# Expert and head mixing of a routed attention layer as block-diagonal matmuls, with the rows re-laid through DRAM

**Profile.** One profiled execution on the slowest core, in us unless ns is written; L12 is line 12 of the kernel. 1 busy time (PEld: TensorE's weight loads), 2 busy tenths in 40 slices (PEclk: granted clock), 3 DMA queues, 4 the chain that ended last, 5 costly groups with the idle time before them and its releaser, 6 DMA issues.

```text
span 2972.1 us, 40485 instructions
## 1 busy us (share of the span) xinstructions
PE 2639.7 (89%) x13861; PEld 2057.1 (69%) x13954; DVE 2481.2 (83%) x2699; ACT 1199.4 (40%) x3645; POOL 485.6 (16%) x486
## 2 busy tenths in 40 slices
PE   5668688999999998989999999989899999999988
PEld 4565566767767676767677676767677776777766
DVE  7956998898889898888988898988988888989821
ACT  3222233443435353534434353534444343535332
POOL 0000003030303021030303030210303030302020
PEclk7677696988979797979889797979798897979676
DMA  6550000000000000000000000000000000000000
GB/s 176 134 136 4 4 1 4 1 5 4 5 4 5 5 1 8 1 9 1 5 4 5 4 2 8 1 9 1 9 1 5 4 5 4 1 4 1 4 4 4
DMA packets 49737, 44.09 MB, mean 15 GB/s; under 512 B 27492, under 2 KB 44772, under 8 KB 49444
## 3 DMA queue, kind: packets, MB, share of 16 engines
q1 hardware_dynamic: 48228, 36.81, 4.8%
q10 hardware_dynamic: 1280, 4.20, 0.6%
HBM read 24.22 MB, written 18.09 MB: 14 GB/s over the span
## 4 chain that ended last, share of the span: by engine, by line
issue 36%; PE 34%; POOL 14%; DVE 11%; DMA 2%; ACT 1%; SPq 1%; DVEq 0%; POOLq 0%; ACTq 0%
PE bank L812 18%; POOL rg L1800 4%; PE bank L683 4%; PE bank L898 3%; DVE arena L1622 3%; POOL qk_pad L1822 2%; DVE negmax L1589 2%; PE bank L1017 2%; DVE arena L1612 2%; PE bank L760 2%; PE bank L1015 2%; DVE arena L1582 1%; POOL qk_pad L1824 1%; POOL rstd L1769 1%; POOL rqk L1760 1%
## 5 line engine op out<-in xcount | busy, mean ns | idle before, releaser
L1220 ACT ACTIVATE arena<-bank,negmax 128x256 f32<-128x256 f32 (+1 forms) x1024 | 448.8, 447 | 423.6 <-DVE negmax L1589 420.1
L683 PE MATMUL bank<-ident,arena 128*128 128x128 f32 x2470 | 441.9, 314 | 151.3 <-ACT arena L1226 45.6
L812 PE MATMUL bank<-arena 128*128 128x64 f32 (+2 forms) x3200 | 527.4, 303 | 46.8 <-DVE arena L1516 46.8
L683 PEld LDWEIGHTS bank<-ident,arena 128*128 128x128 f32 x2470 | 333.8, 161 | 320.8 <-issue 149.7
L812 PEld LDWEIGHTS bank<-arena 128*128 128x128 f32 x3200 | 487.2, 223 | 65.6 <-DVE arena L1516 47.0
L1622 DVE TENSOR_REDUCE arena<-arena 128x256 f32<-128x2048 f32 (+1 forms) x128 | 495.0, 3867 | 1.7
L1582 DVE TENSOR_REDUCE arena<-arena 128x256 f32<-128x2048 f32 x128 | 473.3, 3698 | 1.7
L1589 DVE TENSOR_REDUCE negmax<-bank 128x2 f32<-128x512 f32 x512 | 348.8, 684 | 56.9 <-PE bank L1017 50.9
L1226 ACT ACTIVATE arena<-bank 128x512 f32<-128x512 f32 (+1 forms) x512 | 281.1, 549 | 229.4 <-PE bank L683 229.2
L1769 POOL TENSOR_TENSOR rstd<-ve,minus_half 128x2 f32<-128x2 f32 x96 | 67.3, 705 | 1514.3 <-DVE ve L1482 1294.6
L1612 DVE TENSOR_TENSOR arena<-arena 128x2048 f32<-128x2048 f32 x128 | 293.9, 2296 | 4.5
(11 more groups left out here) (207 smaller groups left out, 3701.9 us busy)
## 6 DMA issues: line engine op xcount, KB each, us to landing
x0s<-arena ACTq DMA_DIRECT2D x16, 256.0 KB, 4.5
fc_fold<-arena SPq DMA_DIRECT2D x4, 1024.0 KB, 9.5
pj_fold<-arena SPq DMA_DIRECT2D x4, 1024.0 KB, 10.0
arena<-x0s SPq DMA_DIRECT2D x32, 128.0 KB, 2.4
out<-arena SPq DMA_DIRECT2D x16, 256.0 KB, 4.1
arena<-L_ffn_fc_mix SPq DMA_DIRECT2D x2, 1024.0 KB, 5.7
arena<-L_ffn_pj_mix SPq DMA_DIRECT2D x2, 1024.0 KB, 5.0
arena<-L_ffn_Wq SPq DMA_DIRECT2D x1, 1024.0 KB, 7.1
```

What stands on the lines that cost most here:

```text
L683: return pe.transpose(o, i, ident[0:k, 0:k])
L812: last = pe.matmul(o, lhs(i), rhs(i), start=(i == 0), stop=(i == n - 1))
L1220: last = act.activation(probs[place(p, n)][:, t, 0:widths[t]], S_BANKS[place(p, n)][:, t * T:t * T + widths[t]], ACT.Exp, bias=negmax[:, p ...
```

**Starting point.**

| what | value |
|---|---|
| median of the timed runs | 2958.97 us |
| span of the profiled execution | 2972.1 us |
| TensorE matmul busy | 2639.7 us (89%), 13861 instructions |
| TensorE weight load busy | 2057.1 us (69%) |
| VectorE busy | 2481.2 us (83%), 2699 instructions |
| ScalarE busy | 1199.4 us (40%) |
| GpSimd busy | 485.6 us (16%) |
| DMA | 44.09 MB; the engines idle after the setup but for 1 to 9 GB/s |

**Task.**

```python
B, T, DIM = (2, 512, 256)                 # here 16 sequences of 256 tokens
H, DH, E, K = (16, 64, 8, 2)
q = jnp.einsum('btc,hdc->bhtd', x, Wq)
k = jnp.einsum('btc,hdc->bhtd', x, Wk)
gate_v = jnp.einsum('btc,hec->bthe', x, Ws)
w, sel = jax.lax.top_k(gate_v, K)
mix_v = jnp.einsum('bthk,bthke->bthe', jax.nn.sigmoid(w), jax.nn.one_hot(sel, E))
proj_v = jnp.einsum('btc,edc->bted', x, Wv)
v = jnp.einsum('bthe,bted->bhtd', mix_v, proj_v)            # expert mixing
probs = jax.nn.softmax(jnp.einsum('bhid,bhjd->bhij', q * scale, k), axis=-1)
attn = jnp.einsum('bhij,bhjd->bihd', probs, v)
gate_o = jnp.einsum('btc,hec->bthe', x, Wd)
_, sel_o = jax.lax.top_k(gate_o, K)
mask_o = jax.nn.one_hot(sel_o, E).sum(axis=3)
res = jnp.einsum('bthe,bthd,efd->bthf', mask_o, attn, Wo)   # head mixing, then Wo
return res.sum(axis=2)
```

**Patch.** Rows of a token group are laid on the partitions, so that mixing becomes a matmul. For the experts: 16 tokens by 8 experts fill 128 partitions; for each half (8 tokens) a 64x128 block-diagonal matrix of the mixing weights (v_blk, one product on VectorE) multiplies the experts' rows. For the heads: 8 tokens by 16 heads fill 128 partitions, and a block-diagonal 0/1 matrix (o_blk) sums them by expert, which gives the transposed result at once, so that ye_turn goes. Five tensors go out to DRAM and come back re-laid: experts (512 KB), weights (128 KB), picks (128 KB), values (1 MB) and heads (1 MB) in every sequence. The softmax scale is applied in a_part, on VectorE instead of ScalarE. The slots are reordered. A shortened diff:

```diff
+TG = 8
+NG = T // TG
 BESIDE = [
-    ... (v_mul, v_sum, o_mul, o_sum pieces in 23 of 32 slots)
+    [(MIDDLE, "keep_h1"), (MIDDLE, "o_blk"), (FRONT, "x_turn"), (BACK, "keep_h3")],
+    [(FRONT, "qkv", 0, 0), (FRONT, "qkv", 0, 1)],
+    [(FRONT, "qkv", 1, 0), (FRONT, "qkv", 1, 1)],
+    [(FRONT, "squares"), (FRONT, "q_turn"), (LOAD, "load")],
+    [(FRONT, "kv_sum")],
+    [(FRONT, "out1")],
+    [(FRONT, "norm1"), (MIDDLE, "o_mix", 0)],
+    [(FRONT, "h1_turn"), (MIDDLE, "o_mix", 1), (MIDDLE, "out2", 0), (MIDDLE, "out2", 1)],
+    [(FRONT, "gates"), (FRONT, "v_proj", 0), (FRONT, "v_proj", 1), (FRONT, "v_ship"), (MIDDLE, "norm2")],
+    [(FRONT, "top", 0), (FRONT, "top", 1), (MIDDLE, "h2_turn"), (FRONT, "qk_proj", 0)],
+    [(FRONT, "top", 2), (FRONT, "top", 3), (FRONT, "mix_ship"), (MIDDLE, "lin_proj"), (FRONT, "qk_proj", 1)],
+    [(MIDDLE, "lin_scores"), (FRONT, "qk_proj", 2)],
+    [(MIDDLE, "lin_vals"), (FRONT, "qk_proj", 3)],
+    [(MIDDLE, "out3"), (FRONT, "v_blk", 0), (FRONT, "v_blk", 1)],
+    [(FRONT, "v_mix", 0), (FRONT, "v_back", 0), (MIDDLE, "norm3")],
+    [(FRONT, "v_mix", 1), (FRONT, "v_back", 1), (MIDDLE, "rms1"), (FRONT, "qk_proj", 4)],
+    [(MIDDLE, "scale1"), (FRONT, "qk_proj", 5)],
+    [(MIDDLE, "y_turn"), (FRONT, "qk_proj", 6)],
+    [(FRONT, "qk_proj", 7)],
+    [(BACK, "att_norm")],
+    [(BACK, "att_turn"), (MIDDLE, "gqa_proj")],
+    [(BACK, "out4")],
+    [(BACK, "rms2")],
+    [(BACK, "scale2")],
+    [(BACK, "y2_turn")],
+    [(MIDDLE, "qk_scale"), (MIDDLE, "rope")],
+    [(BACK, "fc", 0)],
+    [(BACK, "fc", 1)],
+    [(BACK, "fc", 2)],
     [(BACK, "fc", 3)],
+    [(BACK, "pj", 0)],
+    [(BACK, "pj", 1), (BACK, "norm4"), (BACK, "finish"), (MIDDLE, "rope_turn")],
 ]
 # SyncE (DMA)
+            by_group = lambda ap, d: ap.rearrange("(g t) (r d) -> (t r) g d", t=2 * TG if ap.shape[1] // d == E else TG, d=d)
+            def v_ship(p):
+                sp.wait_ge(g_done.sem, g_done.at(p, 1, ("v_proj", NT - 1)))
+                sp.dma_start(experts_d.rearrange("(t p) m -> p t m", p=P), v_exp[:]).then_inc(experts_out, 16)
+                sp.wait_ge(experts_out, p.sequence(16, 16))
+                sp.dma_start(experts, by_group(experts_d, DH)).then_inc(experts_in, 16)
+            def mix_ship(p):
+                sp.wait_ge(dve_step.sem, dve_step.at(p, 4, ("top", 3)))
+                sp.dma_start(mix_d.rearrange("(t p) m -> p t m", p=P), mix.rearrange("p t e h -> p t (e h)")).then_inc(mix_out, 16)
+                sp.dma_start(picks_d.rearrange("(t p) m -> p t m", p=P),
+                             picked[:, :, H:2 * H, :].rearrange("p t h e -> p t (h e)")).then_inc(picks_out, 16)
+                sp.wait_ge(mix_out, p.sequence(16, 16))
+                sp.dma_start(mix_te, by_group(mix_d, H)).then_inc(mix_in, 16)
+                sp.wait_ge(picks_out, p.sequence(16, 16))
+                sp.dma_start(picks_th, by_group(picks_d, E)).then_inc(picks_in, 16)
+            def v_back(p, t):
+                sp.wait_ge(g_done.sem, g_done.at(p, 2, ("v_mix", t)))
+                half = slice(t * NG // NT, (t + 1) * NG // NT)
+                sp.dma_start(by_group(values_d, DH)[:, half, :], v_rows[:, half, :]).then_inc(values_out[t], 16)
+                sp.wait_ge(values_out[t], p.sequence(16, 16))
+                sp.dma_start(v_h[:, t, :], values_d[t * P:(t + 1) * P, :]).then_inc(values_in, 16)
+            def a_part(p, c):
+                sp.wait_ge(v_done.sem, v_done.at(p, 1, ("a_weigh", 4 * c + 3)))
+                cols = slice(256 * c, 256 * c + 256)
+                sp.dma_start(heads_d.rearrange("(t p) m -> p t m", p=P)[:, :, cols], att[:, :, cols]).then_inc(heads_out, 16)
+                if c == 3:
+                    sp.wait_ge(heads_out, p.sequence(64, 64))
+                    for t in range(NT):
+                        half = slice(t * NG // NT, (t + 1) * NG // NT)
+                        sp.dma_start(heads[:, half, :], by_group(heads_d, DH)[:, half, :]).then_inc(heads_in[t], 16)
 # TensorE
             def a_weigh(p, n):
+                if n == 0:
+                    pe.wait_ge(values_in, p.sequence(32, 32))
                 if n % 4 == 0:
-                    pe.wait_ge(dve_step.sem, dve_step.at(p, 1, ("v_sum", n // 4, NT - 1)))
-            def ye_turn(p):
-                ... (8 transposes of y_e)
+            def v_mix(p, t):
+                if t == 0:
+                    pe.wait_ge(experts_in, p.sequence(16, 16))
+                pe.wait_ge(dve_step.sem, dve_step.at(p, 1, ("v_blk", t)))
+                pair = [g_bank(p, 1), g_bank(p, 2)]
+                for g in range(NG // 4):
+                    at = t * NG // 4 + g
+                    for odd in range(2):
+                        rows = slice(64 * odd, 64 * odd + 64)
+                        last = pe.matmul(pair[odd][:, g * DH:(g + 1) * DH], blk_v[rows, at, :, :].rearrange("p t h -> p (t h)"),
+                                         experts[rows, at, :], start=True, stop=True)
+                        if g == NG // 4 - 1:
+                            last.then_inc(g_full.sem, 1)
+            def o_mix(p, t):
+                pe.wait_ge(heads_in[t], p.sequence(16, 16))
+                if t == 0:
+                    pe.wait_ge(dve_step.sem, dve_step.at(p, 1, ("o_blk",)))
+                bank = g_bank(p)
+                for g in range(NG // NT):
+                    at = t * NG // NT + g
+                    for odd in range(2):
+                        o = bank[64 * odd:64 * odd + 64, :].rearrange("p (e k) -> p e k", e=E // 2)[:, :, g * TG:(g + 1) * TG]
+                        last = pe.matmul(o, heads[:, at, :],
+                                         blk_o[:, at, :, :].rearrange("p (e z) t -> p z e t", z=2)[:, odd], start=True, stop=True)
+                last.then_inc(g_full.sem, 1)
 # VectorE: v_mul, v_sum, o_mul, o_sum go; in their place
+            def v_blk(p, t):
+                if t == 0:
+                    dve.wait_ge(mix_in, p.sequence(16, 16))
+                half = slice(t * NG // 4, (t + 1) * NG // 4)
+                shape = [P, NG // 4, TG, H]
+                mark(p, dve.tensor_tensor(blk_v[:, half, :, :], mix_te[:, half, :].unsqueeze(2).to_broadcast(shape),
+                                          same_v[:].unsqueeze(1).unsqueeze(3).to_broadcast(shape), ALU.mult))
+            def o_blk(p):
+                dve.wait_ge(picks_in, p.sequence(16, 16))
+                shape = [P, NG * E, TG]
+                mark(p, dve.tensor_tensor(blk_o.rearrange("p g e t -> p (g e) t"), ...
+            def a_part(p, c):
+                hs = slice(4 * c, 4 * c + 4)
+                dve.wait_ge(v_full.sem, v_full.at(p, 1, ("a_weigh", 4 * c + 3)))
+                step(p, dve.reciprocal(rinv[:, :, hs], sums[:, :, hs]))
+                dve.tensor_tensor(att[:, :, 256 * c:256 * c + 256].rearrange("p t (h d) -> p t h d", d=DH),
+                                  V_BANK[:].rearrange("p (t h d) -> p t h d", t=NT, d=DH),
+                                  rinv[:, :, hs].unsqueeze(3).to_broadcast([P, NT, 4, DH]), ALU.mult).then_inc(v_done.sem, 1)
```

More of the change, by code:

```diff
@@ L46 @@
 NEG = -1e30
-N_LOADS, N_CONSTS = 22, 9
+N_LOADS, N_CONSTS = 22, 11
+TG = 8
+NG = T // TG
 LOAD, FRONT, MIDDLE, BACK = range(4)
@@ L91 @@
+    [(FRONT, "qk_proj", 7)],
[9 more added lines that the diff above has]
+    [(BACK, "fc", 2)],
     [(BACK, "fc", 3)],
-    [(BACK, "pj", 0), (FRONT, "o_mul", 0, 0, 0)],
-    [(BACK, "pj", 1), (FRONT, "o_mul", 0, 0, 1), (FRONT, "o_sum", 0, 0, 0), (BACK, "norm4"),
-     (BACK, "finish"), (MIDDLE, "rope_turn")],
+    [(BACK, "pj", 0)],
@@ L126 @@
 assert len(LAG) == len(ORDER)
-LATE = ("out1", "pj", "norm4", "gqa_proj", "rms1", "rms2", "norm3", "scale2", "lin_scores")
+LATE = ("out1", "pj", "norm4", "gqa_proj", "rms1", "rms2", "norm3", "scale2", "lin_scores", "a_part")
 def dve_order():
@@ L266, in tower_kernel @@
         pj_fold = nc.dram_tensor("pj_fold", (2, 2, HID // BLK, BLK, D), F32, kind="Internal").ap()
+        experts_d = nc.dram_tensor("experts_d", (T, E * DH), F32, kind="Internal").ap()
+        mix_d = nc.dram_tensor("mix_d", (T, E * H), F32, kind="Internal").ap()
+        picks_d = nc.dram_tensor("picks_d", (T, H * E), F32, kind="Internal").ap()
+        values_d = nc.dram_tensor("values_d", (T, H * DH), F32, kind="Internal").ap()
+        heads_d = nc.dram_tensor("heads_d", (T, H * DH), F32, kind="Internal").ap()
         w_qkv = sb("w_qkv", [P, ND, 3 * D])
@@ L289, in tower_kernel @@
         rank = sb("rank", [P, E])
+        same_v = sb("same_v", [P, TG])
+        same_o = sb("same_o", [P, TG])
         rope_c = sb("rope_c", [P, NT, 8])
@@ L370, in tower_kernel @@
         esig = loop.take(NT, H, E)
-        mix = esig
-        maskd = loop.take(NT, H, E)
+        mix = loop.take(NT, E, H)
         v_exp = loop.take(NT, E * DH)
@@ L380, in tower_kernel @@
         v_h = loop.take(NT, H * DH)
-        sums_prod = loop.take(2 + H // 2, E * DH)
```

(71 more changed lines are left out.)

**After the run.** Change in run time: +5.3%.

The changed kernel takes 3128.44 us (3102.72 to 3151.65), the kernel before 2959.1 us in the same runs: a ratio of 1.0527, 95% interval 1.0457 to 1.0597. It is slower by 5.3%, where 2880 us was forecast. One of the changed kernel's four executions, 3151.65 us, fell in a slower state of the chip and is left out of the ratio.

A forecast was written before the change was run, and what follows sets the result against it. VectorE and TensorE were taken to bound rounds of about 150 us together. TensorE's 128 us plus 13 to 19 added gave a 141 to 147 us floor; with 3 us waiting, about 146 a round: 2880 us, range 2760 to 3050.

The forecast's parts named there:

- The clock should stay near full once VectorE holds nothing up.: TensorE's granted clock, in windows 1.00 or 0.61 before, was to stay near full, giving about 146 us a round.
- VectorE and TensorE bound the rounds together; VectorE stops being a bound.: In each round, VectorE nearly full and TensorE mostly busy; the change takes 97 us per sequence off VectorE, adding about 8.
- a round of 150 us: Length of a round before the change: the span less some 260 us of setup, over 18 rounds.
- what the forecast gave for everything: Net gain forecast for the whole change: 4 to 5 us a round over some 17 rounds, about 80 us.
- the 128 us of full-clock work: TensorE's work in a round before the change, estimated; with the added matmuls it gave a floor of 141 to 147 us.
- The change adds 13 to 19 us of TensorE work per sequence, at full clock.: Mixing matmuls on TensorE: experts 6.7 us, heads 7 to 13 us, less 1 us given back by ye_turn.
- The softmax scale in a_part, a part of 8 us of VectorE time.: On VectorE, v_blk, o_blk and the scaling in a_part together add about 8 us per sequence.
- The trips through DRAM leave 3 us of waiting a round, and if they run longer the kernel is slower, 3040 us.: Heads' store and re-laid read take 10 to 12 us against three slots; overrunning DMAs give 3040 us; slower overall: 0.33.

**Why the prediction was wrong.**

The forecast was faster, 2880 us; the kernel took 3128.44 us, a ratio of 1.0527. The main cause is that the softmax scale was moved into the step that empties the one V bank (the accumulator that all weighings share), on VectorE. With the copy alone back on ScalarE and the scale applied behind it, the kernel took 2965.93 us, ratio 1.003. That edit alone separates slower by 5.3% from no change. It does not make the kernel faster than before; the ratios of the runs stack up as follows, from the kernel before:

| step | ratio | worth |
|---|---|---|
| VectorE's mixing products and sums cut to an eighth, nothing else | 0.916 | -249 us |
| to: the new order, the trips through DRAM, v_blk and o_blk, few mixing matmuls, scale behind the copy | 0.9652 | +146 us |
| to: all mixing matmuls | 1.003 | +112 us |
| to: the scale in the copy out of the V bank | 1.0527 | +147 us |

(Worth: the difference of two ratios times 2960 us.)

- *The clock should stay near full once VectorE holds nothing up.* This is the step that failed. With VectorE relieved and nothing else changed, the clock still took 308 us, against 372 before. In the changed kernel TensorE is busy 91% of the span and the clock took 437 us. Of the 138 us by which the trace got shorter when the copy went back to ScalarE, 110 are the clock's. The waits themselves were short: on the scale 34 times 0.9 us on average. From one of these waits on the clock was at half for 17 us in 6 of 16 rounds, and in 13 of 16 with v_blk put ahead of out3, a kernel with some 20 us less idle time that took 3190.5 us. The forecast priced a wait by its length alone. That these waits bring the half clock was argued from where the stretches begin, and is not shown: eight rounds had the same wait and no stretch at it.

- *VectorE and TensorE bound the rounds together; VectorE stops being a bound.* Right, and undervalued. With VectorE relieved and nothing else changed, the kernel before took 2725.65 us, and TensorE's idle time after the setup fell from 240 to 82 us. The forecast set TensorE's work against a round of 150 us. That length was too short: the setup and 18 rounds were divided into the span, but the first and last rounds are short, and full rounds were 163.8 us long. Per sequence the relief was some 15 us, three times what the forecast gave for everything. And the 128 us of full-clock work that it took for a round would be 2304 us over 18 rounds, where the trace has 2101: the surplus stood where a term for the clock was missing, so that the sum met the time before by luck.

- *The change adds 13 to 19 us of TensorE work per sequence, at full clock.* Oversized by two. The traces show 2215 less 2101 us, 114 over 16 sequences, which is 7 us each. Leaving most of these matmuls out took 112 us off with the scale behind the copy and 106 us off the changed kernel. Both parts were sized from 105 ns for an instruction with 128 weight rows and 128 weight columns. In the head mixing, with 64 weight columns and 32 moving ones, 64 instructions take 1.99 us at full clock, 31 ns each. In the expert mixing, with 64 weight rows, 32 take 3.68 us, 115 ns each, but at a granted clock of 0.50, which would be some 57 ns at full clock (an estimate, half of the measured step):

```profile
1547.44 1.99 PE bank L1000 x64
...
1688.52 3.68 PE L985 MATMUL bank<-arena 64*128 64x64 f32 x32 [0.80 <-DVE arena L1641]
```

- *The softmax scale in a_part, a part of 8 us of VectorE time.* In the kernel before, ScalarE copied the bank and VectorE multiplied the scale into the small head masks; the change put a product over 512 elements on VectorE in the place of that copy. It was counted as work on an engine that is not full, and that it was; what counts is that it stands between the last read of the V bank and the next weighing. The copy on ScalarE took 0.6 us and was done before the next weighing; on VectorE it is a reciprocal of 0.19 and a product of 0.69 us, behind a reduction of 0.69 us for the next head. The forecast put no wait and no cost in the clock on this step; undone, it gave 147 us.

- *The trips through DRAM leave 3 us of waiting a round, and if they run longer the kernel is slower, 3040 us.* The side was named, not the reason. The transfers landed in 2.1 to 5.4 us, and the head matmuls waited for theirs 0.4 us in the whole run.

Open is how the 146 us of the second step divide between the new order, the two VectorE products and the transfers. The traces of the two kernels are 83 us apart (that of the relieved kernel is of an execution 36 us above its median): idle time up from 82 to 140 us, work by 22 and the clock's loss by 3. Of the idle time 22.2 us is the wait between the qkv stages that share a slot and 18.9 us the wait for v_blk. No run undid the order.

A wait that no run took away is the longest of a full round, ahead of the first scores of the fourth block. In the kernel with the scale behind the copy it comes in 12 rounds, 2.4 to 3.1 us each, and from inside it the clock is at half for 17 us each time; the kernel before with VectorE relieved has the wait too, 32.0 us in 12. The change did not bring it:

```profile
PE bank L1086 <- issue: 31.1, 12, 3.1
```

**What to carry to other kernels.**

Do not price a wait of TensorE by its length alone; look at the clock behind it. Here 1 us of waiting for a shared accumulator bank was followed by 17 us at 1.2 GHz in 6 of 16 rounds, and the edit that took away 29 us of such waits gave 147 us. When a step that empties such a bank is given more to do, or goes to an engine that does other things first, do the copy alone and the arithmetic behind it, even if that is one instruction more. And before trading one engine's work for another's, run the kernel with that work only cut down: it gives the most the trade can win with the order as it is, here 8.4%, and then says how much the replacement may cost.

**What the runs showed of the hardware.**

The granted clock fell where TensorE showed no gap. In the kernel with the scale behind the copy, from 1683 us on (length, busy by engine, clock, DMA):

```profile
1682.98:1684.98 2.00, 2.00 (x11) 1.23 (x10) 0.00 (x0) 1.84 (x9) 0.00 (x0) 1.00 0.00 0
1684.98:1686.98 2.00, 2.00 (x15) 1.59 (x14) 1.63 (x6) 0.49 (x1) 0.00 (x0) 0.97 0.00 0
1686.98:1688.98 2.00, 1.20 (x6) 0.49 (x7) 1.97 (x4) 0.00 (x0) 1.63 (x1) 0.50 0.00 0
```

Among the work there are matmuls that read only 16 or 64 of the 128 partitions; whether that has a part in it no run shows. The clock is down before the 0.80 us wait begins. The same stretch was in 13 of 16 rounds, and the run with the projections moved earlier did not have it, but had as much half clock elsewhere. The expert matmuls stand in this stretch: of their 28 groups of 32 instructions in that kernel 27 ran at a granted clock of 0.50.

The step between the head-mixing matmuls was 31 ns, for 32 moving columns at full clock. The Trainium skill, page "TensorE: Matmul & The Clock Gate", section "Wait — 56ns, not 53.3ns?", gives about 25 ns as the least from start to start; the 31 ns are in line with that.
